# Four of five MLP rounds: layer products in fp32 or as three products of rounded high and low parts

**Profile.** How to read it: one execution, slowest core, us unless ns; L and a number is a source line. 1 busy time by engine, 2 the same in 40 slices (tenths; PEclk the granted TensorE clock), 3 DMA queues, 4 the chain that set the end, 5 groups by cost and what they waited for, 6 DMA issues and landing times.

```text
span 2088.8 us, 27219 instructions
## 1 busy us (share of the span) xinstructions
PE 1876.2 (90%) x9132; PEld 1463.7 (70%) x9132; DVE 1750.9 (84%) x2383; ACT 1303.9 (62%) x1242; POOL 68.6 (3%) x23
## 2 busy tenths in 40 slices
PE   7989887789853988888888999999999999999997
PEld 3555544455543988888876777888788888887776
DVE  1788887799989999999957888888888888888997
ACT  1546544555543766666665767777777777776664
POOL 0000000000000011111121000000000000000000
PEclk9999998899986999999999999999999999999999
DMA  9756554576750544444457988999999999999993
GB/s 395 294 201 217 205 216 166 204 259 245 256 183 27 178 165 158 159 160 161 161 202 283 330 331 327 340 344 346 346 346 339 339 339 347 345 344 351 345 342 145
DMA packets 75798, 545.26 MB, mean 261 GB/s; under 512 B 8545, under 2 KB 8545, under 8 KB 9825
## 3 DMA queue, kind: packets, MB, share of 16 engines
q1 hardware_dynamic: 75744, 544.51, 71.2%
HBM read 542.38 MB, written 2.10 MB: 261 GB/s over the span
## 4 chain that ended last, share of the span: by engine, by line
PE 47%; DVE 38%; issue 10%; ACT 2%; POOL 1%; DMA 1%; DVEq 1%; SPq 0%; ACTq 0%; POOLq 0%
PE acc L361 40%; DVE ring L1100 7%; DVE ring L839 7%; PE epi L361 6%; DVE t L839 4%; DVE work L842 4%; DVE adj_lo L839 3%; DVE sc L839 2%; DVE sc L842 2%; DVE work L839 2%; DVE stats L850 1%; ACT adj_hi L747 1%; DVE t L842 1%; DVE t L845 1%; POOL value_hi L349 1%
## 5 line engine op out<-in xcount | busy, mean ns | idle before, releaser
L839 DVE TENSOR_TENSOR adj_lo<-ring,adj_hi 128x2048 fp32r<-128x2048 f32 x383 | 872.5, 2291 | 181.2 <-ACT adj_hi L747 178.6
L747 ACT ACTIVATE adj_hi<-ring 128x2048 fp32r<-128x2048 f32 x383 | 729.8, 1912 | 100.2 <-PE acc L361 99.6
L361 PE MATMUL acc<-adj_hi,value_hi 128*128 128x512 f32 x1280 | 536.0, 419 | 11.3 <-POOL value_lo L350 5.7
L361 PE MATMUL acc<-adj_hi,value_lo 128*128 128x512 f32 x1280 | 501.1, 391 | 0.0
L361 PE MATMUL acc<-adj_lo,value_hi 128*128 128x512 f32 x1280 | 501.0, 391 | 0.0
L361 PE MATMUL acc<-x_gru,work 128*128 128x128 f32 x2048 | 285.5, 286 | 50.1 <-ACT work L693 49.9
L361 PEld LDWEIGHTS acc<-x_gru,work 128*128 128x128 f32 x2048 | 260.8, 200 | 58.6 <-ACT work L693 58.2
L361 PEld LDWEIGHTS acc<-adj_hi,value_hi 128*128 128x128 f32 x1280 | 241.6, 189 | 78.6 <-issue 25.5
L361 PEld LDWEIGHTS acc<-adj_lo,value_hi 128*128 128x128 f32 x1280 | 241.7, 189 | 66.3 <-issue 19.0
L361 PEld LDWEIGHTS acc<-adj_hi,value_lo 128*128 128x128 f32 x1280 | 241.2, 188 | 51.2
L693 ACT ACTIVATE work<-epi 128x512 f32<-128x512 f32 x256 | 141.2, 593 | 83.4 <-PE epi L540 83.4
(11 more groups left out here) (132 smaller groups left out, 1742.3 us busy)
## 6 DMA issues: line engine op xcount, KB each, us to landing
ring<-in_adj SPq DMA_DIRECT2D x448, 1024.0 KB, 4.8
ring<-in_adj_rows SPq DMA_DIRECT2D x64, 1024.0 KB, 5.0
xT<-in_x_feats SPq DMA_DIRECT2D x1, 2048.0 KB, 26.2
out<-x_gru SPq DMA_DIRECT2D x8, 256.0 KB, 5.4
x_in<-in_x_nodes SPq DMA_DIRECT2D x1, 1792.0 KB, 9.1
w<-in_weights SPq DMA_DIRECT2D x1, 1024.0 KB, 12.9
x_in<-in_x_nodes SPq DMA_DIRECT2D x1, 256.0 KB, 3.2
brow<-in_rows SPq DMA_DIRECT2D x1, 256.0 KB, 13.7
```

Of the source, the lines that this page charges most:

```text
L361: return nc.tensor.matmul(o, lhsT, rhs, start=start, stop=stop)
L747: nc.scalar.activation(adj_hi[hi_buffer(p, c)][:, :, :], ring[:, c, :, :], ACT.Copy).then_inc(hi_ready, 1)
L839: return v.tensor_tensor(o, a, b, op)
```

**Old kernel.**

| | before |
|---|---|
| median of 3 runs | 2088.06 us (2085.45 to 2090.38) |
| the profiled execution | 2090.61 us, span 2088.8 us |
| TensorE busy | 1876.2 us, 90% |
| VectorE busy | 1750.9 us, 84% |
| ScalarE busy | 1303.9 us, 62% |
| HBM over the span | 261 GB/s |
| granted TensorE clock, mean | 0.958 |

**Task.**

```python
def _mlp(x, W1, b1, W2, b2, W3, b3):
    a = jax.nn.leaky_relu
    x = a(x @ W1 + b1, NEG_SLOPE)
    x = a(x @ W2 + b2, NEG_SLOPE)
    return a(x @ W3 + b3, NEG_SLOPE)
u, v = (u_node_feats, v_node_feats)
for _ in range(NUM_ROUNDS):          # 3
    v = _mlp(uv_adj_mat @ u, uv_W1, uv_b1, uv_W2, uv_b2, uv_W3, uv_b3)
    u = _mlp(vu_adj_mat @ v, vu_W1, vu_b1, vu_W2, vu_b2, vu_W3, vu_b3)
return v
...
x = _layernorm(x + _L3_gnn_ref(x, L3_gnn_v_node_feats, adj, adj, ...), axis=-1)
```

**Modification.** The second and third layer of rounds two to four, and the second of round five, take three rounded products (high weight by high value, high weight by low value, low weight by high value) in place of one fp32 product. For this ScalarE rounds `t[k]` and VectorE subtracts, in memory that the other `t` buffers share, and once, ahead of round one, the weights are split over their own memory. The slots are moved: on TensorE from chunks 0, 1, 2 to chunks 1, 3, 5; the bias and activation on ScalarE and VectorE from chunks 2, 3, 4 to 2, 4, 6, with the splits behind chunks 3 and 5, and the splitting of the next values from chunk 5 to chunk 7. Round five's final part moves one chunk later.

```diff
--- before.py
+++ after.py
...
 SCORE_SLOT = 4
-HIDDEN_AT, LAST_ASK_AT, LAST_SQRT_AT, LAST_END_AT = 2, 4, 5, 6
+LIN_AT, SPLIT_AT, NEXT_HI_AT = (2, 4, 6), (3, 5), 7
+LATE_SLOTS = (1, 3, 5)
+HIDDEN_AT, LAST_ASK_AT, LAST_SQRT_AT, LAST_END_AT = 2, 5, 6, 7
 (W_MSG, W_IH, W_HH, W_EMBED, W_TOP, W_BOT, W_UV, W_VU, W_ALL) = (0, 1, 4, 7, 8, 9, 10, 13, 16)
...
 def hidden_before(r, b):
     return b * linear_per_block(r) + r * 3 * BLOCKS
+def parts_per_block(r):
+    return 0 if r == 0 else 2 if r < ROUNDS - 1 else 1
+def parts_before(r, b):
+    return b * parts_per_block(r) + sum(parts_per_block(k) for k in range(r)) * BLOCKS
 class Steps:
...
         x_hi = over("x_hi", work_at + 3 * 4 * HALF_ROW, len(split_chunks(GRU)), QT, F)
         x_lo = over("x_lo", x_in_at, TILES, F)
         result = x_gru
-        w = sb("w", W_ALL, P)
+        w, w_at = sb_at("w", W_ALL, P)
         cols = sb("cols", C_ALL)
         bias_rz = sb("bias_rz", 2)
         brow = sb("brow", R_ALL, F)
...
         bias_sq = sb("bias_sq", 2)
         aggT = sb("aggT", BW)
         sqT = sb("sqT", BW)
-        t = [sb(f"t{i}", BW) for i in range(6)]
+        t, t_at = zip(*(sb_at(f"t{i}", BW) for i in range(6)))
+        t_hi = [over(f"t_hi{k}", t_at[3 + k], BW) for k in range(2)]
+        t_lo = [over(f"t_lo{k}", t_at[k], BW) for k in range(2)]
+        w_hi = over("w_hi", w_at, 4, P)
+        w_lo = over("w_lo", w_at + 4 * 4 * P, 4, P)
         score_row = xT
         mask = work[:, 0:2, :]
         turned = [work[:, 2 + i // QT, (i % QT) * BW:(i % QT + 1) * BW] for i in range(TURN_BUFS)]
...
         small_asked, small_done = sem("small_asked"), sem("small_done")
         nodes_ready = sem("nodes_ready")
         hidden_lin, hidden_ready = sem("hidden_lin"), sem("hidden_ready")
+        hidden_hi, hidden_lo = sem("hidden_hi"), sem("hidden_lo")
+        w_hi_ready, w_lo_ready = sem("w_hi_ready"), sem("w_lo_ready")
         next_hi_ready = sem("next_hi_ready")
         score_ready = sem("score_ready")
         logits_ready = sem("logits_ready")
...
                     pe.wait_ge(hidden_ready, hidden_before(r, b) + 1)
                     mm(e[1][:, :], weight(k + 1), t[0][:, :]).then_inc(mm_done, 1)
+                def in_parts(b, n):
+                    pe.wait_ge(hidden_lo, parts_before(r, b) + n + 1)
+                    m = 2 * (r % 2) + n
+                    mm(e[1 + n][:, :], w_hi[:, m, :], t_hi[n][:, :], stop=False)
+                    mm(e[1 + n][:, :], w_hi[:, m, :], t_lo[n][:, :], start=False, stop=False)
+                    mm(e[1 + n][:, :], w_lo[:, m, :], t_hi[n][:, :],
+                       start=False).then_inc(mm_done, 1)
                 def third(b):
                     pe.wait_ge(hidden_ready, hidden_before(r, b) + 2)
                     mm(e[2][:, :], weight(k + 2), t[1][:, :]).then_inc(mm_done, 1)
...
                 if head:
                     return {0: first, 1: second, 2: third, 3: next_first}
                 if r < ROUNDS - 1:
-                    return {0: second, 1: third, 2: next_first}
-                return {0: second, 1: third_nodes}
+                    return dict(zip(LATE_SLOTS, (lambda b: in_parts(b, 0),
+                                                 lambda b: in_parts(b, 1), next_first)))
+                return {1: lambda b: in_parts(b, 0), 2: third_nodes}
             slots = [{0: gru_msg, 1: gru_gates, 4: gru_turn, 6: gru_turn_back, 7: gru_embed},
                      {1: hyper_out}, {}]
...
                     else:
                         aggregate_split(p, b, bank)
+                if p == MLP0 + 1:
+                    pe.wait_ge(w_lo_ready, 1)
                 one(0, 0)
                 if p == GRU:
...
                     nc.scalar.activation(hi.rearrange("p q f -> p (q f)"), e[3][:, :],
                                          ACT.Copy).then_inc(next_hi_ready, 1)
+            def round_hidden(r, b, k):
+                act.wait_ge(hidden_ready, hidden_before(r, b) + (k + 1))
+                nc.scalar.activation(t_hi[k][:, :], t[k][:, :], ACT.Copy).then_inc(hidden_hi, 1)
             def final_root(b):
                 small(small_before(PASSES - 1, b) + 1, ACT.Sqrt)
...
             def stages(r, b):
                 def after(c):
-                    if HIDDEN_AT <= c < HIDDEN_AT + 4 + (r == 0):
+                    if r == 0 and HIDDEN_AT <= c < HIDDEN_AT + 5:
                         mlp(r, b, c - HIDDEN_AT)
+                    if r and c in LIN_AT:
+                        mlp(r, b, LIN_AT.index(c))
+                    if r and c in SPLIT_AT and SPLIT_AT.index(c) < parts_per_block(r):
+                        round_hidden(r, b, SPLIT_AT.index(c))
+                    if r and c == NEXT_HI_AT:
+                        mlp(r, b, 3)
                     if r == ROUNDS - 1 and c == LAST_SQRT_AT:
                         final_root(b)
...
             attn(BLOCKS - 1, last=True)
             act.wait_ge(adj_used, MLP0 * BLOCKS * CHUNKS)
+            for m, k in enumerate((W_UV + 1, W_VU + 1)):
+                nc.scalar.activation(w_hi[:, 2 * m:2 * m + 2, :], w[:, k:k + 2, :],
+                                     ACT.Copy).then_inc(w_hi_ready, 1)
             for r in range(ROUNDS):
                 p = MLP0 + r
                 if r == 0:
...
                     round_hi(p, 0, stages(r - 1, BLOCKS - 1))
                 with act.Fori(1, BLOCKS) as b:
                     round_hi(p, b, stages(r, b - 1))
-            for stage in range(2):
-                mlp(ROUNDS - 1, BLOCKS - 1, stage)
+            mlp(ROUNDS - 1, BLOCKS - 1, 0)
+            round_hidden(ROUNDS - 1, BLOCKS - 1, 0)
+            mlp(ROUNDS - 1, BLOCKS - 1, 1)
             final_root(BLOCKS - 1)
         @block.vector
...
                 dve.wait_ge(hidden_lin, hidden_before(r, b) + (k + 1))
                 leaky(t[k][:, :], t[3 + k][:, :]).then_inc(hidden_ready, 1)
+            def split_hidden(r, b, k):
+                dve.wait_ge(hidden_hi, parts_before(r, b) + k + 1)
+                tt(t_lo[k][:, :], t[k][:, :], t_hi[k][:, :].bitcast(FP32),
+                   ALU.subtract).then_inc(hidden_lo, 1)
             def next_lo(r, b):
                 hi, lo = split[(r + 1) % 2]
...
             def stages(r, b):
                 def after(c):
-                    k = c - HIDDEN_AT - (r == 0)
-                    if 0 <= k < linear_per_block(r):
+                    k = c - HIDDEN_AT - 1
+                    if r == 0 and 0 <= k < linear_per_block(r):
                         hidden(r, b, k)
-                    if r < ROUNDS - 1 and k == 3:
+                    if r == 0 and k == 3:
+                        next_lo(r, b)
+                    if r and c in LIN_AT and LIN_AT.index(c) < linear_per_block(r):
+                        hidden(r, b, LIN_AT.index(c))
+                    if r and c in SPLIT_AT and SPLIT_AT.index(c) < parts_per_block(r):
+                        split_hidden(r, b, SPLIT_AT.index(c))
+                    if 0 < r < ROUNDS - 1 and c == NEXT_HI_AT:
                         next_lo(r, b)
                     if r == ROUNDS - 1 and c == LAST_ASK_AT:
                         final_ask(b)
...
             with dve.Fori(1, BLOCKS) as b:
                 steps.restart()
                 attn(b, b - 1)
+            for m, k in enumerate((W_UV + 1, W_VU + 1)):
+                dve.wait_ge(w_hi_ready, m + 1)
+                last = tt(w_lo[:, 2 * m:2 * m + 2, :], w[:, k:k + 2, :],
+                          w_hi[:, 2 * m:2 * m + 2, :].bitcast(FP32), ALU.subtract)
+            last.then_inc(w_lo_ready, 1)
             for r in range(ROUNDS):
                 steps.restart()
                 p = MLP0 + r
...
                     steps.restart()
                     subtract_hi(p, b, stages(r, b - 1))
             steps.restart()
-            for k in range(2):
-                hidden(ROUNDS - 1, BLOCKS - 1, k)
+            hidden(ROUNDS - 1, BLOCKS - 1, 0)
+            split_hidden(ROUNDS - 1, BLOCKS - 1, 0)
+            hidden(ROUNDS - 1, BLOCKS - 1, 1)
             final_ask(BLOCKS - 1)
             final_end(BLOCKS - 1)
```

**Outcome.** The edit cost 3.5% of the run time.

| | before | after |
|---|---|---|
| median | 2087.74 us (5 runs, 2083.89 to 2090.38) | 2159.67 us (5 runs, 2158.14 to 2163.9) |
| ratio | | 1.0351, 95% interval 1.0336 to 1.0366 |
| span of the profiled execution | 2088.8 us | 2157.6 us |
| TensorE busy | 1876.2 us | 1889.8 us |
| VectorE busy | 1750.9 us | 1779.9 us |

What follows compares the result with a forecast made beforehand. TensorE was taken to bound rounds two to four, VectorE nearly round five. Added were 46 us for 24 blocks, 5 us in round five and 1 us for splitting weights; forecast 2138 us, range 2105 to 2158.

Steps and rivals of the forecast that it cites:

- The step on the cost of one product: TensorE's layer products: one fp32 costs about 0.87 us, three rounded ones 0.68; saves 0.19 us each, 10.6 us for 56 layers.
- The chain from the late product to the split: Rounds two to four: from the late product's start through ScalarE's rounding and VectorE's work to the new split, 13.8 us.
- The wait: TensorE in rounds two to four wants the split at X+11.7, gets it at X+13.8, and stands for 2.1 us.
- The other two parts of a block: Rounds two to four: second split 6.4 us after the first one's use instead of 6.1, then another 6.1 us.
- The step that failed: Block sum for rounds two to four: about 26.3 us in place of 24.4, +1.9 us for each of 24 blocks, +46 us.
- Round five: One more VectorE operation per block on a nearly full engine adds 8 x 0.65 = 5 us.
- The way to the other side: Four buffers keep ScalarE and VectorE ahead, TensorE stays full, only the 10.6 us saving shows: 2077 us; faster had chance 0.07.
- The splitting of the weights: Splitting the weights, once ahead of round one, adds 1 us.

**Why the prediction had the direction and cause right and the size too small.**

The prediction was 2138 us with a range of 2105 to 2158 us; the kernel took 2159.67 us, against 2087.74 us before. It forecast 50 us of loss, and 72 us were measured. (Its terms, 46 + 5 + 1, add up to 52 us, so to 2140 us; the 2 us change nothing below.)

**Main cause.** In rounds two to four (24 blocks) the next values' first layer product stands behind chunk 5 in place of 2 (the late product). ScalarE can round the next block's chunks only after it, VectorE subtracts after ScalarE, and the split of the hidden values stands behind four of these subtractions. It is ready some 1.84 us after TensorE has run out of work, in 23 of the 24 blocks. With that product one chunk earlier, and every split kept, the kernel took 2102.67 us: 57 of the 72 us were gone. The late place alone does no harm: with all products at their new places but in fp32, without any split, the kernel took 2082.53 us. It is the late product and the added split together that stop TensorE. Of the 72 us, the wait makes 47 and the falls of TensorE's clock behind it 17.

**The step on the cost of one product, right.** An fp32 layer product was put at 0.87 us and three rounded ones at 0.68 us. Where nothing is waited for they start at 1569.37, 1569.59 and 1569.82 us, and the next one at 1570.05. Behind a wait the three take 0.80 us (1561.50 to 1562.30), so less is saved there. The Trainium skill, page "FP8 and Floating Point Precision", section "TensorE Precision Notes", gives four passes through the array to true fp32; 0.87 us against 0.227 us for one rounded product is 3.8 to 1, which agrees. The saving of 0.19 us is real where nothing is waited for, and is swallowed by a wait that ends when VectorE is done.

**The chain from the late product to the split, right.** It was forecast at 13.8 us; in the trace it is 1547.71 to 1561.50, 13.79 us. The wait was forecast at 2.1 us and measured at 1.84. The other two parts of a block, forecast at 6.4 and 6.1 us, took 6.48 and 6.29. A block without a fall of the clock takes 26.54 us, forecast 26.3. The first of the 24 blocks has no late product ahead of it and waits 0.22 us; the other 23 lose 23 x (26.54 - 24.48) = 47 us by this alone. The forecast had 46.

**The step that failed: a term was missing.** The sum let TensorE go on at full clock after the wait. In 14 of the blocks the granted clock fell to 1.2 GHz soon after it, 7 or 8 products started 0.43 us apart, and the block took 27.8 us in place of 26.5. That is 14 x 1.24 = 17 us, and it was measured by itself: with eight products whose result nobody reads put into each wait, so that TensorE was busy for 568 of 570 us, all blocks took 26.5 us and the kernel 2142.65 us, 17 us less and inside the range. The falls put the time just above it. The page of the kernel before had a sign of it, where the slices with the lowest clock (8, 8, 8 and 6) have TensorE busy for 7, 7, 5 and 3 tenths:

```profile
PE   7989887789853988888888999999999999999997
...
PEclk9999998899986999999999999999999999999999
```

**Round five, nearly the right sum from a wrong reading.** The forecast added one VectorE operation to a block, 5 us in all; measured from block to block it is about 4 us (24.92 to 25.36 us a block), and 2 us more behind the last one. With round five's layer back in fp32 and all else as changed, though, the kernel took 2147.55 us, 12 us less. The split there costs 1.5 us a block, since it also delays ScalarE's next rounding, and the new places give back 1.0.

**The way to the other side, that four buffers hide the moved work: true of half of the change.** With the new places and fp32 products the kernel took 2082.53 us, 0.9979 of before. ScalarE and VectorE stood as long for the late product as in the changed kernel, and TensorE never: the activation was ready 0.85 us ahead of its use. The move spends the lead of ScalarE and VectorE, and the splits then have none to run in. The splits with all products at their old places were not run, only with the late one moved back by a chunk; there the kernel was still 16 us above the kernel before, most of it in blocks of 24.93 in place of 24.48 us.

**The sum.** The profiled executions are cut here at ScalarE's first bias step of round two, of round five and of the last block:

| | before | after | difference |
|---|---|---|---|
| all ahead of it | 1315.2 us | 1312.3 us | -2.9 us |
| rounds two to four | 587.5 us | 653.0 us | +65.5 us |
| round five up to its last block | 173.0 us | 177.2 us | +4.1 us |
| the rest | 13.0 us | 15.2 us | +2.2 us |

The 65.5 us are the 47 us of the wait, the 17 us of the clock and about 1 us in the first block. The three stretches that hold the moved layers add up to 72 us, and the medians are 72 us apart. The stretch ahead of them took from 1310.8 to 1315.2 us in the six profiles, so its -2.9 us are not put down to the change. The splitting of the weights, forecast at 1 us, puts two operations, 0.63 us in all, between ScalarE's wait and its first rounding of round one; it was not taken out by itself.

**What to carry to other kernels.**

Where engines take turns in fixed order, count a saving on the engine that sets the time only when the others' chain has been laid out from its last wait to the next use: here a product 2.7 us earlier was worth 57 us, and 0.19 us per product nothing. When a forecast holds a recurring wait of TensorE, even one of 1.8 us, price what the clock does after it as well, and look in the page for stretches where TensorE stands and the granted clock is down. A difference between two block times can be the sum of a gain and a loss; undo one part before naming its cause.

**What the runs showed that was not expected.**

Waits of the same length and place, 1.73 to 1.87 us, were followed by a fall of TensorE's clock in 14 cases of 23 and by none in 9. What decides between the two is not shown. Each fall lasted 7 or 8 products (about 3.4 us) and lengthened its block by 1.24 us. Eight products whose result nobody reads, 1.98 us of TensorE's time in a block, made the kernel 17 us faster.
